# Rows as fp16 halves, turned by DMA transposes and scattered whole into each expert's region

## The chip, the cores and the metric

The kernel runs on one core of one Trainium2 chip. The metric is the device time of one execution in microseconds (us), as the median of several runs. The engines are PE (TensorE; PEld is its weight load), DVE (VectorE), ACT (ScalarE), POOL (GpSimd) and SP (SyncE, which here only issues DMAs).

## The reference

8192 tokens of 512 numbers are normalised, and from the result come an attention branch and a mixture of experts; the output is x + attention * silu(experts). The attention runs over the 16 heads of one token, with a causal mask over them, and its second einsum names the weights' index and the values' index apart, so each output is the sum of a softmax's weights times the sum of the values over the heads; the kernel computes just that.

```python
xn = _layernorm(x, axis=-1)                                  # (2, 4096, 512)
qkv = jnp.einsum('bsm,mhd->bshd', xn, Wqkv) + bqkv           # 16 heads of 96 = 3 x 32
q, k, v = jnp.split(qkv, 3, axis=-1)
attn = _flash_attention(q, k, v, use_causal_mask=True)         # within: 'hqk,hvd->hqd'
s = jnp.einsum('bshd,hdm->bsm', attn, Wout) + bout
logits = jnp.dot(xf, w_gate)                                 # 8 experts
top_logits, top_idx = jax.lax.top_k(logits, 2)
weights = jax.nn.softmax(top_logits, axis=-1)
h0 = jax.lax.ragged_dot(sorted_x, wi_0, group_sizes)         # 512 -> 256
h1 = jax.lax.ragged_dot(sorted_x, wi_1, group_sizes)
out_sorted = jax.lax.ragged_dot(jax.nn.silu(h0) * h1, wo, group_sizes)
x = x + s * _silu(out)
```

## The kernel before, in words

Products are made from fp16 or fp32r halves: a value is split into a high and a low part, and hi*hi, hi*lo and lo*hi are added. Four parts run one after another, each a block in which every engine has its own program and waits on semaphores.

`prepare` loads and splits the weights, builds the mask and constants, and fills `lists` with zeros.

`attend_and_route` goes over 64 tiles of 128 tokens, in NB = 8 batches u of T = 8 steps s; a step works on several tiles at different lags. For tile i = 8u + s: SP loads x into one of two buffers `xs`; DVE takes the statistics (L607 to L610); POOL computes rstd by a power (L463); DVE normalises (L620). SP stores the rows to `xn_rows` in DRAM (fp32). PE turns the tile with four transposes (L758), ACT and DVE make the halves `xT_hi` (L493) and `xT_lo` (L625), and PE multiplies with wk, wq and the side weights (L730 to L732) two steps later, after a bias product (L126). DVE turns k and q (L638), ACT spreads k into `k_diag` (L505, two buffers), PE makes scores (L770) four steps after the tile's first, and DVE and ACT make the softmax sums (L615 to L630). In the steps 1 to 4 of the next batch DVE chooses the two experts of each token and gives each a place (L587 to L597). POOL then scatters the token's number, four bytes, into `lists` at that place (L455), in parts spread over the steps 5 to 7 and 0 to 2. In step 3 POOL also makes an all-reduce for an expert's weights (L467). On POOL everything is in program order, the power of a step first. After the loop DVE builds tables of which expert and which rows each of 136 slot tiles has.

`experts` goes over the 136 tiles: SP loads the tile's list (L850), POOL gathers the rows (L868), PE turns them (L973), ACT and DVE split them (L884, L919), PE multiplies up (L956 to L958), ACT and DVE make tanh, gate and inter (L901, L930, L934), PE turns inter (L986) and multiplies down (L998 to L1002), and SP stores (L854).

`combine` gathers each token's two expert rows, mixes them, makes the attention output and writes the result.

Of the kernel before, what the change touches and what calls it, by code (L numbers as in the profile page):

```python
# [40 lines left out]
P = 128  # L41
# [9 lines left out]
REGION = TOKENS  # L51
# [71 lines left out]
def add_bias(bank, sb, tensor, n):  # L123

    rows = slice(GROUP * n, GROUP * n + 2)
    tensor.matmul(bank[:], sb["ones_r"][rows], sb["biases"][rows], start=True, stop=False)  # L126
# [11 lines left out]
def prepare(nc, dram, sb, banks):  # L138

    with ExitStack() as own:  # L140
# [12 lines left out]
        zeros = t("zeros", [P, EXPERTS * REGION // P], I32)  # L153
# [3 lines left out]
        rowno, rowf = t("rowno", [P, 2], I32), t("rowf", [P, 3], F32)  # L157
        second = t("second", [P, BLOCKS, 2], F32)
# [7 lines left out]
        stored = sem("prep_stored")  # L166

        ZEROED = 7
        with nc.Block() as block:
            @block.sync  # L170
            def _(sp):
# [10 lines left out]
                sp.wait_ge(consts, ZEROED)  # L182
                sp.dma_start(dram["lists"].rearrange("(p n) o -> p (n o)", p=P), zeros[:]).then_inc(stored, 16)
                sp.wait_ge(stored, 16)

            @block.gpsimd
            def _(pool):
# [5 lines left out]
                g.memset(sb["mask"][:], 0.0).then_inc(consts, 1)  # L193
                g.memset(onesf[:], 1.0).then_inc(consts, 1)
                g.memset(zeros[:], 0).then_inc(consts, 1)
                g.iota(rowno[:], pattern=[[0, 2]], base=0, channel_multiplier=1).then_inc(rows_ready, 1)
                g.iota(second[:], pattern=[[0, BLOCKS], [HEADS, 2]], base=0, channel_multiplier=0,
# [8 lines left out]
                g.iota(sb["token"][:], pattern=[[P, TILES]], base=0, channel_multiplier=1)  # L206
# [8 lines left out]
                for b in range(GROUPS):  # L215
# [4 lines left out]
                    pool.wait_ge(consts, n + 1)  # L220
                    first = part[:, :, 0:HEADS]
                    g.affine_select(out=first, in_=first, compare_op=ALU.is_ge, fill=MASKED, base=HEADS - 1,
                                    pattern=[[0, BLOCKS], [0, HEADS]], channel_multiplier=-1).then_inc(consts, 1)
                    n += 2
# [14 lines left out]
            def _(dve):  # L239
# [3 lines left out]
                st.did(v.tensor_copy(sb["ones_r"][:], onesf[:]))  # L243

                dve.wait_ge(rows_ready, 2)
                st.did(v.tensor_scalar(rowno[:, 0:1], rowno[:, 0:1], GROUP - 1, None, ALU.bitwise_and))
                st.did(v.tensor_scalar(rowno[:, 1:2], rowno[:, 1:2], HEADS, None, ALU.bitwise_and)); st.wait()
# [67 lines left out]
def attend_and_route(nc, dram, sb, banks):  # L315
# [8 lines left out]
    with ExitStack() as own:  # L324
# [63 lines left out]

        T = ROUTE_TILES
        NB = TILES // T  # L390
        BANK_XS = banks[0:2]
        BANK_Q, BANK_K, BANK_S, BANK_SIDE, BANK_RANK = banks[2:7]


# [917 lines left out]
```

## Time and profile before

| | |
|---|---|
| Median of 3 runs | 1721.06 us (1719.71 to 1721.52) |
| Profiled execution | 1723.78 us, its span 1721.3 us |
| Granted clock of PE, mean | 0.94 |
| PE busy | 1466.7 us (85%) |
| DVE busy | 1054.2 us (61%) |
| ACT busy | 667.2 us (39%) |
| POOL busy | 546.5 us (32%) |

The span in 40 slices of 43 us each; a digit is the busy share in tenths, DMA the share of the 16 DMA engines:

```profile
PE   0798787887788888804999999999999998999998
DVE  5588575866676767661444444444444444899999
PEclk9999898989889989956999999999999998999999
DMA  2233535363535454302433344433443333687786
```

The first 17 slices are the preparation and the attention loop, the 18th is nearly empty for PE (the change to the experts), slices 19 to 33 are the experts, the rest is combine. Matmuls are pipelined and their ends are modelled, so the distance from one start to the next tells the pace of PE, not the duration of one.

### The profile page before, as it was taken

To read this page: it belongs to the slowest core of one execution; us is meant where nothing else is said; L and a number is where in the kernel's file an instruction comes from. 1 tells how busy PE (TensorE), PEld (TensorE's weight loads), DVE (VectorE), ACT (ScalarE), POOL (GpSimd) and SP (SyncE) were. 2 spreads that over 40 slices of the span, in tenths; PEclk is the share of its full clock that TensorE was granted. 3 is DMA by queue.
4 is the path that set the end of the run, shared out by engine and by line. 5 is a ranking of instruction groups with operands and counts; after the bars stand their busy time and mean duration, and the time that the engine had idled before them with its cause. 6 is when DMAs were issued, how large, how long until landed. Compare 5 with 4: busy or idle time off the path is not lost. (4 is left out here: it accounts for less than half of the span.)

```text
span 1721.3 us, 32020 instructions
## 1 busy us (share of the span) xinstructions
PE 1466.7 (85%) x9221; PEld 893.2 (52%) x9285; DVE 1054.2 (61%) x2000; ACT 667.2 (39%) x1141; POOL 546.5 (32%) x568
## 2 busy tenths in 40 slices
PE   0798787887788888804999999999999998999998
PEld 0354343444444444402666666666666665667675
DVE  5588575866676767661444444444444444899999
ACT  1354343443434343401444444444444442444443
POOL 2112313131414140431112211122111222788886
PEclk9999898989889989956999999999999998999999
DMA  2233535363535454302433344433443333687786
GB/s 103 87 104 51 60 65 59 73 65 63 63 71 60 74 57 77 37 1 68 118 114 110 110 112 118 112 110 110 113 117 112 110 110 125 216 262 256 255 263 226
DMA packets 115023, 190.05 MB, mean 110 GB/s; under 512 B 35281, under 2 KB 43473, under 8 KB 114993
## 3 DMA queue, kind: packets, MB, share of 16 engines
q1 hardware_dynamic: 79152, 107.80, 23.3%
q0 software_dynamic: 25216, 69.30, 15.5%
q10 hardware_dynamic: 10624, 12.58, 6.6%
q8 instruction: 15, 0.25, 0.1%
q14 instruction: 16, 0.12, 0.0%
HBM read 120.08 MB, written 69.53 MB: 110 GB/s over the span
## 5 line engine op out<-in xcount | busy, mean ns | idle before, releaser
L868 POOL DMA_INDIRECT xg<-xn_rows_scratch,rows x136 | 128.9, 948 | 520.4 <-PE psum L973 473.5
L505 ACT ACTIVATE k_diag<-k_turned,qk_inv 32x512 f32<-32x512 f32 x256 | 184.0, 719 | 199.1 <-DVE k_turned L638 174.5
L956 PE MATMUL psum<-wi_hi,xgT_hi 128*128 x544 | 206.9, 380 | 0.3 <-issue 0.3
L957 PE MATMUL psum<-wi_lo,xgT_hi 128*128 x544 | 206.7, 380 | 0.0
L958 PE MATMUL psum<-wi_hi,xgT_lo 128*128 x544 | 206.7, 380 | 0.0
L930 DVE SCALAR_TENSOR_TENSOR gated<-th,psum 128x256 f32<-128x256 f32 x136 | 57.3, 422 | 227.9 <-ACT th L901 227.9
L919 DVE TENSOR_TENSOR xgT_lo<-psum,xgT_hi 128x512 f16<-128x512 f32 x136 | 94.1, 692 | 124.1 <-ACT xgT_hi L884 124.1
L463 POOL TENSOR_TENSOR rstd<-rstd,minus_half 128x1 f32<-128x1 f32 x64 | 36.3, 567 | 420.0 <-DVE rstd L610 352.1
L758 PE MATMUL psum<-ident,xs 128*128 128x128 f32 x256 | 47.3, 314 | 124.7 <-DVE xs L620 124.2
L884 ACT ACTIVATE xgT_hi<-psum 128x512 f16<-128x512 f32 x136 | 81.2, 597 | 182.2 <-PE psum L973 182.2
L455 POOL DMA_INDIRECT lists_scratch<-number,place x128 | 128.4, 1003 | 47.6 <-issue 39.0
L973 PE MATMUL psum<-ident,xg 128*128 128x128 f32 x544 | 84.0, 277 | 61.0 <-DMA xg<-xn_rows_scratch,rows 60.9
L998 PE MATMUL psum<-wo_hi,iT_hi 128*128 x272 | 132.3, 486 | 1.1 <-ACT iT_hi L890 1.1
L901 ACT ACTIVATE th<-psum,half_inv 128x256 f32<-128x256 f32 x136 | 64.6, 475 | 155.9 <-PE psum L958 154.3
L126 PE MATMUL psum<-biases,ones_r 2*128 2x512 f32 x192 | 97.7, 509 | 16.2 <-issue 10.7
L770 PE MATMUL psum<-k_diag,q_turned 128*32 128x128 f32 x2048 | 88.0, 314 | 27.3 <-issue 20.0
L973 PEld LDWEIGHTS psum<-ident,xg 128*128 128x128 f32 x544 | 66.0, 141 | 86.9 <-DMA xg<-xn_rows_scratch,rows 61.4
L1226 PE MATMUL psum<-wout_hi,hT_hi 128*128 128x512 f32 x256 | 109.2, 427 | 0.0
L1002 PE MATMUL psum<-wo_hi,iT_lo 128*128 x272 | 107.1, 394 | 0.0
L1000 PE MATMUL psum<-wo_lo,iT_hi 128*128 x272 | 107.0, 394 | 0.0
L730 PE MATMUL psum<-wk_hi,xT_hi 128*128 128x512 f16 x256 | 104.4, 408 | 0.0
L498 ACT ACTIVATE weight<-weight 128x512 f32<-128x512 f32 x64 | 40.2, 629 | 164.9 <-DVE weight L617 160.1
(214 smaller groups left out, 3349.4 us busy)
## 6 DMA issues: line engine op xcount, KB each, us to landing
expert_rows_scratch<-e_out SPq DMA_DIRECT2D x136, 256.0 KB, 3.2
xs<-in_x_rows SPq DMA_DIRECT2D x64, 256.0 KB
xn_rows_scratch<-xs SPq DMA_DIRECT2D x64, 256.0 KB
xr<-in_x_rows SPq DMA_DIRECT2D x64, 256.0 KB
out<-final SPq DMA_DIRECT2D x64, 256.0 KB
raw<-in_wi ACTq DMA_DIRECT2D x16, 512.0 KB
raw<-in_wo ACTq DMA_DIRECT2D x8, 512.0 KB
rows<-lists_scratch SPq DMA_DIRECT2D x136, 0.5 KB, 2.0
```

Of the source, the lines that this page charges most:

```text
L455: pool.indirect_dma_start(dram["lists"], IndirectOffsetOnAxis(place[:, k, j:j + 1], 0), number[:, j:j + 1], None).then_inc(scattered, 16)
L505: last = a.activation(k_diag[s % 2][part, :, group, :], k_turned[part, :].rearrange("p (b c) -> p b c", c=GROUP), ACT.Copy, scale=sb["qk_i ...
L730: m.matmul(out, xT_hi[par][:, k, :], weights_hi[:, k, :], start=start and k == 0, stop=False)
L868: pool.indirect_dma_start(xg[s][:], None, dram["xn_rows"], IndirectOffsetOnAxis(rows[s][:, 0:1], 0)).then_inc(gathered[s], 16)
L956: m.matmul(banks[2 + o][:], xT_hi[o][:, k, :], weights("wi_hi", e, k), start=k == 0, stop=False)
L957: m.matmul(banks[2 + o][:], xT_hi[o][:, k, :], weights("wi_lo", e, k), start=False, stop=False)
L958: last = m.matmul(banks[2 + o][:], xT_lo[o][:, k, :], weights("wi_hi", e, k), start=False, stop=k == KD - 1)
L973: last = m.transpose(banks[s][:, P * k:P * k + P], xg[s][:, P * k:P * k + P], sb["ident"][:])
L998: m.matmul(banks[6 + s][:], iT_hi[s][:, k, :], weights("wo_hi", e_down, k), start=k == 0, stop=False)
L1000: m.matmul(banks[6 + s][:], iT_hi[s][:, k, :], weights("wo_lo", e_down, k), start=False, stop=False)
L1002: last = m.matmul(banks[6 + s][:], iT_lo[s][:, k, :], weights("wo_hi", e_down, k), start=False, stop=k == KF - 1)
L1226: m.matmul(out[:], hT_hi[b][:, c, :], w_hi[:, c, :], start=False, stop=False)
```

## The change

The rows are kept as two fp16 halves. ACT and DVE make them from the normalised rows in SBUF (`rows_hl`: high half, low half), SP turns them with one DMA transpose per tile into `xT`, and stores them as they are to `xn_rows` (fp16, 1024 numbers a row). There is no transpose on PE and no copy out of PSUM for them. Places are filled with whole rows: SP loads a tile of `xn_rows` back into `sorted_rows` (two buffers) and POOL scatters it twice into `sorted`, once for each of the two experts of a token. `lists` is gone. Eight more scatters of zeros pad the regions at the end. In the experts SP loads each tile by one DMA transpose from `sorted` into one of four `xgT`. `k_diag` has one buffer in place of two, and its use waits for the scores of the tile before. DVE's stream transposes write without a stride, and those who read q and k do it with one. The bias product takes all 128 rows of `biases`, picked by `bias_rows`.

```diff
+        SENT = {5: (0,), 6: (1,), 7: (2,), 0: (3,), 1: (4,), 2: (5,), 3: (6, 7)}
+        def sent(u, s):
+            v = u - 1 if s >= 5 else u - 2
+            return [(v, j) for j in SENT.get(s, ()) if in_range(v, NB)]
...
             def _(sp):
+                def send(v, j):
+                    b = j % 2
+                    after(sp, scattered[b], 32 * (T // 2 * v + j // 2))
+                    sp.wait_ge(xn_out[b], 16 * (T // 2 * v + j // 2 + 1))
+                    sp.sem_inc(sp_gate, 1)
+                    sp.dma_start(sorted_rows[b][:], dram["xn_rows"][bass.ds((T * v + j) * P, P), :]
+                                 ).then_inc(rows_in[b], 16)
...
                         if in_range(i, TILES):
-                            after(sp, turned, i - XBUFS + 1)
-                            after(sp, xn_out[b], 16 * before)
-                            sp.dma_start(xs[b][:], dram["x_rows"][bass.ds(i * P, P), :]).then_inc(x_in[b], 16)
...
+                            sp.wait_ge(lo_ready, i + 1)
+                            after(sp, side_done, i - XBUFS + 1)
+                            sp.dma_start_transpose(xT[b][:].rearrange("p o k t -> p (o k) t"),
+                                                   rows_hl[b][:].rearrange("p o n -> p (o n)")).then_inc(xT_in[b], 16)
+                            if in_range(i + XBUFS, TILES):
+                                load(i + XBUFS, b)
+                            sp.dma_start(dram["xn_rows"][bass.ds(i * P, P), :],
+                                         rows_hl[b][:].rearrange("p o n -> p (o n)")).then_inc(xn_out[b], 16)
+                        for v, j in sent(u, s):
+                            send(v, j)
...
             def _(pool):
+                def scatter(v, j):
+                    b = j % 2
+                    pool.wait_ge(place_ready, v + 1)
+                    pool.wait_ge(rows_in[b], 16 * (T // 2 * v + j // 2 + 1))
+                    pool.sem_inc(pool_gate, 1)
+                    for k in range(2):
+                        pool.indirect_dma_start(dram["sorted"], IndirectOffsetOnAxis(place[:, k, j:j + 1], 0),
+                                                sorted_rows[b][:], None).then_inc(scattered[b], 16)
...
+                        for v, j in sent(u, s):
+                            scatter(v, j)
...
+                for e in range(EXPERTS):
+                    pool.indirect_dma_start(dram["sorted"], IndirectOffsetOnAxis(pad_row[:, e:e + 1], 0),
+                                            sorted_rows[0][:], None).then_inc(padded, 16)
...
             def _(act):
+                            act.wait_ge(xn_ready, i + 1)
+                            a.activation(rows_hl[b][:, 0, :], xs[b][:], ACT.Copy).then_inc(hi_ready, 1)
...
-                            after(act, scores_done, i - 1)
+                            after(act, scores_done, i)
...
             def _(dve):
-                                v.transpose(turned_to.rearrange("p (t h) -> p h t", h=HEADS),
-                                            bank[:].rearrange("p (h d) -> p h d", h=HEADS)).then_inc(ready, 1)
+                                v.transpose(turned_to, bank[:]).then_inc(ready, 1)
+                        if in_range(i, TILES):
+                            dve.wait_ge(hi_ready, i + 1)
+                            v.tensor_tensor(rows_hl[b][:, 1, :], xs[b][:], rows_hl[b][:, 0, :], ALU.subtract
+                                            ).then_inc(lo_ready, 1)
...
             def _(pe):
-                            for k in range(KD):
-                                last = m.transpose(BANK_XS[par][:, P * k:P * k + P], xs[b][:, P * k:P * k + P],
-                                                   sb["ident"][:])
...
-                            pe.wait_ge(hi_ready, j + 1)
-                            pe.wait_ge(lo_ready, j + 1)
+                            pe.wait_ge(xT_in[par], 16 * (before + 1))
...
 def experts(nc, dram, sb, banks):
-                        after(sp, gathered[s], 16 * u)
+                        after(sp, up_done, j - 3)
...
-                        sp.dma_start(rows[s][:], dram["lists"][bass.ds(at, P), :]).then_inc(rows_in[s], 16)
+                        sp.dma_start_transpose(xT[s][:].rearrange("p o k t -> p (o k) t"),
+                                               dram["sorted"][bass.ds(at, P), :]).then_inc(gathered[s], 16)
...
-                        pool.indirect_dma_start(xg[s][:], None, dram["xn_rows"],
-                                                IndirectOffsetOnAxis(rows[s][:, 0:1], 0)).then_inc(gathered[s], 16)
...
-                        for k in range(KD):
-                            last = m.transpose(banks[s][:, P * k:P * k + P], xg[s][:, P * k:P * k + P], sb["ident"][:])
-                        last.then_inc(turned, 1)
```

## Rows read from the trace of the kernel before

**Rows 1.** Busy time by stretch (columns named in its head): loop, experts, combine.
```profile
core 0: us, PE busy (x) PEld busy (x) DVE busy (x) ACT busy (x) POOL busy (x), PEclk, DMA share, GB/s
45.00:703.00 658.00, 544.01 (x4603) 282.49 (x4663) 454.85 (x902) 270.26 (x380) 158.72 (x189) 0.91 0.45 69
...
800.00:1430.00 630.00, 629.39 (x3226) 404.22 (x3227) 266.34 (x537) 260.97 (x537) 126.92 (x134) 1.00 0.40 111
1460.00:1700.00 240.00, 227.85 (x992) 167.17 (x990) 232.53 (x361) 100.51 (x175) 196.16 (x160) 0.99 0.78 250
```

**Rows 2.** Timeline, PE, experts: start us, duration us, line, operation, tiles.
```profile
1004.05 0.58 PE L998 MATMUL psum<-wo_hi,iT_hi 128*128 x1
...
1005.62 0.60 PE L973 MATMUL psum<-ident,xg 128*128 128x128 f32 x4
1006.05 0.38 PE L956 MATMUL psum<-wi_hi,xgT_hi 128*128 x1
...
1008.67 0.58 PE L998 MATMUL psum<-wo_hi,iT_hi 128*128 x1
```

**Rows 3.** Timeline, PE, the experts' last tiles, where no new tile follows.
```profile
1429.11 0.58 PE L998 MATMUL psum<-wo_hi,iT_hi 128*128 x1
...
1433.31 0.59 PE L998 MATMUL psum<-wo_hi,iT_hi 128*128 x1
```

**Rows 4.** Timeline, PE, inside the attention loop.
```profile
310.12 0.64 PE L758 MATMUL psum<-ident,xs 128*128 128x128 f32 x4
310.90 1.08 PE L770 MATMUL psum<-k_diag,q_turned 128*32 128x128 f32 x32
```

**Rows 5.** The one line of the rstd power on POOL: count, duration ns, first and last start.
```profile
L463 POOL TENSOR_TENSOR rstd<-rstd,minus_half x64: 549/567/591, 45.1 to 702.9; 128x1 f32<-128x1 f32 x64
```

**Rows 6.** Timeline, POOL, one batch; in brackets idle before and its releaser.
```profile
316.42 0.57 POOL L463 TENSOR_TENSOR rstd<-rstd,minus_half 128x1 f32<-128x1 f32 x1 [7.08 <-DVE rstd L610]
...
330.83 0.59 POOL L463 TENSOR_TENSOR rstd<-rstd,minus_half 128x1 f32<-128x1 f32 x1 [7.47 <-issue]
...
347.18 0.57 POOL L463 TENSOR_TENSOR rstd<-rstd,minus_half 128x1 f32<-128x1 f32 x1 [2.74 <-DVE rstd L610]
347.94 1.05 POOL L455 DMA_INDIRECT lists_scratch<-number,place  x1 [0.20 <-issue]
349.29 0.96 POOL L455 DMA_INDIRECT lists_scratch<-number,place  x1 [0.30 <-issue]
...
355.09 0.57 POOL L463 TENSOR_TENSOR rstd<-rstd,minus_half 128x1 f32<-128x1 f32 x1 [3.57 <-DVE rstd L610]
```

**Rows 7.** Timeline, DVE, a tile of the loop, and a wait that came soon after.
```profile
348.33 0.54 DVE L620 TENSOR_SCALAR xs<-xs,mv,rstd 128x512 f32<-128x512 f32 x1
...
349.38 0.68 DVE L630 TENSOR_REDUCE total<-weight 128x16 f32<-128x512 f32 x1
...
350.88 1.01 DVE L638 STREAM_TRANSPOSE q_turned<-psum 128x512 f32<-128x512 f32 x1
...
371.13 0.69 DVE L607 BATCH_NORM_STATS2 stats<-xs 128x6 f32<-128x512 f32 x1 [11.34 <-DMA xs<-in_x_rows]
```

**Rows 8.** Timeline, SP's queue and DVE, the first loads of the loop.
```profile
33.86 0.82 SPq L420 DMA_DIRECT2D xs<-in_x_rows  x2
...
36.66 0.69 DVE L607 BATCH_NORM_STATS2 stats<-xs 128x6 f32<-128x512 f32 x1 [3.08 <-DMA xs<-in_x_rows]
```

**Rows 9.** DMA issues: tiles, queue, operation, count, KB each, us from issue to landing.
```profile
expert_rows_scratch<-e_out SPq DMA_DIRECT2D x136, 256.0 KB, 3.2
...
xg<-xn_rows_scratch,rows POOLq DMA_INDIRECT x136, 3.6
...
wi_hi<-in_wq SPq DMA_DIRECT2D x2, 512.0 KB, 5.9
```

**Rows 10.** Timeline, end of the attention stage and start of the experts.
```profile
742.89 0.16 DVE L597 CAST place<-i 128x8 int32<-128x8 f32 x1
...
787.79 0.23 DVE L912 TENSOR_SCALAR half_inv<-inv_of 128x136 f32<-128x136 f32 x1 [25.96 <-PEq L411]
...
797.21 1.12 PE L973 MATMUL psum<-ident,xg 128*128 128x128 f32 x4 [60.52 <-DMA xg<-xn_rows_scratch,rows]
```

More of the change, by code:

```diff
@@ L219, in _ @@
                                     pattern=[[0, BLOCKS], [-1, 2 * HEADS]], channel_multiplier=1).then_inc(consts, 1)
[L220 to L224, printed above, removed]
+                    n += 1
                 pool.wait_ge(consts, n)
@@ L250, in _ @@
                 st.did(v.tensor_copy(rowf[:, 2:3], rowno[:, 1:2])); st.wait()
-                st.did(v.tensor_scalar(sb["same_token"][:], second[:], rowf[:, 2:3], None, ALU.is_equal))
+                st.did(v.tensor_scalar(sb["same_token"][:], second[:], rowf[:, 2:3], None, ALU.is_equal)); st.wait()
+                st.did(v.tensor_scalar(second[:], sb["same_token"][:], 1.0, -MASKED, ALU.subtract, ALU.mult)); st.wait()
+                dve.wait_ge(consts, ZEROED + 3 + GROUPS)
+                by_head = sb["mask"][:].rearrange("p b (h t) -> p (b h) t", t=2)
+                st.did(v.tensor_tensor(by_head, by_head, second[:, 0:1, :].to_broadcast([P, BLOCKS * HEADS, 2]), ALU.add))
                 dve.wait_ge(bias_in, 64)
@@ L501, in body @@
                             act.wait_ge(kt_ready, i + 1)
-                            after(act, scores_done, i - 1)
+                            after(act, scores_done, i)
                             for group in range(GROUPS):
                                 part = slice(GROUP * group, GROUP * group + GROUP)
-                                last = a.activation(k_diag[s % 2][part, :, group, :],
-                                                    k_turned[part, :].rearrange("p (b c) -> p b c", c=GROUP), ACT.Copy,
+                                last = a.activation(k_diag[part, :, group, :],
+                                                    by_token(k_turned[part, :]), ACT.Copy,
                                                     scale=sb["qk_inv"][part])
@@ L701, in _ @@
                 st.did(v.tensor_tensor(begin[:], tile_no[:], begin[:], ALU.subtract)); st.wait()
[L702 removed]
+                st.did(v.tensor_scalar(begin[:], begin[:], float(P), None, ALU.mult)); st.wait()
                 st.did(v.scalar_tensor_tensor(out=row_of[:], in0=of_tile[:], scalar=float(REGION), in1=begin[:],
@@ L805, in experts @@
         half_inv, half_inv2 = t("half_inv", [P, SLOT_TILES], F32), t("half_inv2", [P, SLOT_TILES], F32)
-        rows = two("rows", [P, 1], I32)
-        xg = two("xg", [P, D], F32)
-        xT_hi, xT_lo = two("xgT_hi", [P, KD, P], F16), two("xgT_lo", [P, KD, P], F16)
+        xT = [t(f"xgT{i}", [P, 2, KD, P], F16) for i in range(4)]
         th, gated, inter = two("th", [P, FF], F32), two("gated", [P, FF], F32), two("inter", [P, FF], F32)
@@ L816, in experts @@
         tables_ready = sem("tables_ready")
-        rows_in = [sem("rows_in0"), sem("rows_in1")]
-        gathered = [sem("gathered0"), sem("gathered1")]
+        gathered = [sem(f"gathered{i}") for i in range(4)]
         stored = [sem("e_stored0"), sem("e_stored1")]
-        turned, hi_ready, lo_ready = sem("e_turned"), sem("e_hi_ready"), sem("e_lo_ready")
         up_done, th_ready, inter_ready = sem("up_done"), sem("th_ready"), sem("inter_ready")
```

232 lines of the change are left out of this document (106 added, 126 removed).

## The prediction

> **What bounds the kernel now.** I read the busy times by stretch first, because the three stages have different limits. In the combine stage DVE is busy 232.5 of 240 us, so DVE sets it; in the experts stage PE is busy 629.4 of 630 us at granted clock 1.00; in the attention loop PE is busy 544 of 658 us and DVE 455, so neither fills it and waits do the rest [rows 1]. The second view is the timeline of PE in the experts: one tile runs from 1004.05 to 1008.67, 4.62 us, of which the four transposes of the gathered rows hold PE from 5.62 to 6.05, 0.43 us [rows 2]. The third is POOL's timeline in the attention loop. Each tile needs one tiny power on POOL (line 463) before DVE can normalise the rows. Usually that is early: 347.18 to 355.09, 7.9 us a tile. Once in eight tiles an all-reduce stands behind it, and the next power starts 14.4 us later (316.42 to 330.83), not 8 [rows 6]. The fourth is DVE's wait of 11.34 us for a load of x, right after two POOL scatters of four-byte numbers [rows 7]; the loop's 63 distances from power to power sum to 657.8 us, 10.4 each [rows 5].
>
> **Experts: what is removed.** PE loses the four transposes, ACT the high half, DVE the low half. The trace already holds tiles without a transpose: at the stage's end no new tile follows, and L998 goes from 1429.11 to 1433.31, 4.20 us [rows 3]. So the late thing after the transposes, the chain tanh, gate, inter, leaves 4.20 us a tile, 0.42 to 0.43 less. 136 tiles give -58 us. It needs one DMA transpose of 256 KB and one 256 KB store in each 4.2 us. I price bytes by the combine stage: 250 GB/s, 1.05 us for 256 KB [rows 1]; a transposing transfer has no row. Its lower bound is the plain 1.05 us, its upper one the 5.9 us in which a transfer of twice the bytes landed [rows 9]; I take 1.05, since a gather of 2 KB rows landed in 3.6 us beside 3.2 for a plain store [rows 9], so that odd row addresses cost little. SP's part fits: four buffers let it start three tiles ahead, and its issue of two loads took 0.82 us [rows 8]. The start of the stage loses a chain of list load, gather, transposes and halves: from 787.79 to 797.21 for the first transpose [rows 10], and as an estimate 2.5 us more for PE's four transposes and the two halves; a load of the row number, an issue of 1 us and 2.8 us to landing [rows 8] take about 5 in all. -7 us.
>
> **Attention loop: what is removed.** PE's four transposes (0.78 us to the next group [rows 4]) and a shorter bias product take about 1 us off PE's tile. It is worth nothing where PE waits. The four-byte scatters go, and with them perhaps waits such as the 11.34 us; my sum has no such wait any more.
>
> **Attention loop: the wait that is added, and who queues behind it.** In one step s, SP waits for lo_ready of tile s (the last thing DVE makes of it), then issues the transpose, the load of x, the store of xn_rows, and last the load of an older tile's sorted_rows. POOL in the same step s computes the power of s, then waits for that load (rows_in), issues two scatters, and only then comes to the power of s+1. DVE's normalisation of s+1 waits for that power, and lo_ready of s+1 for the normalisation. This is a closed lap through four engines, and the order is the diff's own: before, POOL's scatters waited for nothing that SP did. One lap:
> - POOL's power 0.57 [rows 5].
> - DVE from xs to the low half: these passes, in another order, run from 348.33 to 351.89, 3.56 us [rows 7]. The two stream transposes lose their strided pattern; at the 0.68 of another pass of 512 elements [rows 7] instead of 1.03 that is 0.7 less: 2.9.
> - SP and DMA. The issue of the transpose has no row: between 0.41 (half of 0.82 [rows 8]) and some 3 us, over twice POOL's 1.35 for a scatter of 128 descriptors [rows 6], as an estimate. I take 1.0, near POOL's 1.35, because both spell out many descriptors. Then four transfers of 256 KB follow one another on SP's queue, 4 x 1.05 = 4.2. A lone load lands 2.8 us after issue (33.86 to 36.66 [rows 8]), of which 2.8 - 1.05 - 0.4 = 1.35 is fixed. Sum 6.55. Lower bound: four issues that overlap fully, 3 x 0.4 + 2.8 = 4.0.
> - POOL: two scatters at 1.35 (347.94 to 349.29) and 0.2 before the first [rows 6]: 2.9.
>
> Sum 12.9 us; with the lower bound 10.4. PE's and DVE's own work of a tile, under the 7.9 us that a tile without a stall takes today [rows 6], is inside it, even if PE, granted 0.91 on average in the loop now [rows 1], loses some clock in longer idle stretches.
>
> **How many laps.** Sends begin in the second batch at its sixth step. Of 63 distances 38 hold one send, 6 hold two sends and the all-reduce, 2 the all-reduce alone, 17 neither. The six cost 14.4 + 4 x 1.27 = 19.5 us (four scatters behind the all-reduce; 1.27 is 0.96 and 0.30 of idle), the two 14.4, the seventeen 7.9 [rows 6]. 38 x 12.9 + 6 x 19.5 + 2 x 14.4 + 17 x 7.9 = 490 + 117 + 29 + 134 = 770, against 657.8 now: **+112 us**. With 10.4 us laps 675, +17.
>
> **The tail.** Now the experts start 44.9 us after the last places (742.89 to 787.79 [rows 10]). Then a pair of buffers carries each tile: load 3.2, two scatters 2.7, landing 3.6 [rows 8, 9], 9.5 for two tiles, 4.7 each; eight tiles with the first loads already in, 34; then landing 3.6, eight scatters of padding at 1.27 (10.2), landing 3.6, and as an estimate 1.5 to the next block: 53. **+8 us**; if loads and landings overlap fully, 38, -7. DVE's tables run beside it, as now. The start saves one of two memsets of k_diag on POOL ahead of the first power, as an estimate -2. Single k_diag: ACT now waits until the scores of the tile before are done; PE's products of the next tile hide its four copies, so nothing. The moved mask and bias rows cost DVE some small operations while the weights load: nothing. Combine: PE's bias product is shorter, DVE sets the pace: nothing.
>
> **Sum.** 1721.3 + 112 - 58 - 7 + 8 - 2 = 1774; with 2.5 us outside the span 1777, and the profiled execution (1723.8) stands 2.7 above the median of the three runs, so 1774 for the median. I say 1775.
>
> **A page weighed against the rows.** The rows have 256 KB in 1.05 us. The Trainium skill, VectorE: DVE Perf Modes, section on the three transpose paths, gives 1309 ns for one 128x128 crossbar transpose of 2-byte elements; a tile here is eight of these, 10.5 us if they ran one by one, and by that the sum would be about 3130 us. Its page DMA: Bandwidth & Descriptors (other measured facts) gives 261 GB/s for the transposing DMA with a broken middle dimension, which is the 1.05 us again. No row here decides between them.
>
> **Rivals.**
> 1. *The lap is short (faster), 0.20.* The four transfers overlap and the transpose is issued like a load: lap 10.4, loop +17, tail -7, rest as above: 1721 + 17 - 58 - 7 - 7 - 2 = 1664. It decides at a lap of 11.5 us, where gains and losses meet. For it: the DMA share is only 0.45 in the loop. Against it: one ring of SP, and the transpose is the first on it.
> 2. *The transpose itself is slow, 0.17.* If it holds the queue for 6 us (the 5.9 above), a lap grows by 5 (+188) and an expert tile becomes 6 + 1.05 = 7.05 instead of 4.20 (+388): about 2350. The experts begin to suffer above 4.20 - 1.05 = 3.15 us a transpose. For it: nothing in this trace turns elements on their way, and the 11.34 us wait [rows 7] came while four-byte pieces were in the queues. Against it: no row.
> 3. *The experts gain nothing, 0.08.* The transposes collide with the stores just enough to hold 4.6 us a tile: 1833.
> 4. *Forecast as summed, slower by some per cent, 0.55*: 1735 to 1930, the upper end with an issue of 3 us (38 x 2 = 76) and a transfer of 3 us (38 x 2 = 76).
>
> **Range and chances.** 1665 to 1980 takes in the forecast, rival 3 and most of rival 1, and leaves out rival 2 and a little below. What a measurement can tell from no change is about 0.2%. Faster: rival 1 and a little, 0.21; same 0.03; slower 0.76.
>
> **What would show it.** POOL's power: if the lap holds, its distances are 12 to 14 us in send steps, 19 to 20 at the all-reduce, under 9 at the fifth step of a batch, and the waits name DVE xs waiting for POOL rstd, POOL's scatters for the DMA of sorted_rows. The landing time of the sorted_rows load should be over 4 us from its issue. PE in the experts: L998 to L998 4.20 us; a wait of PE for the DMA of xgT would be rival 2 or 3. The prediction is wrong if PE or DVE is busy without gaps in the loop, if a DMA transpose takes over 3 us, or if scatters of 2 KB rows take POOL much more than 1.3 us each.

## The result and the profile after

The changed kernel takes 1820.63 us (median of 8 runs, 1817.36 to 1823.27), the kernel before 1721.76 us (8 runs, 1717.69 to 1729.31): ratio 1.0567, interval 1.0545 to 1.0588. It is slower by 5.7%. 1775 with a range of 1665 to 1980 was predicted. The profiled execution took 1823.79 us, its span is 1822.0 us, 100.7 more than before.

Where the 100.7 us are, from the starts of marked instructions:

| stretch | before | after | difference | predicted |
|---|---|---|---|---|
| start to first power | 45.1 | 42.6 | -2.5 | -2 |
| loop, 63 distances from power to power | 657.8 | 824.6 | +166.8 | +112 |
| last power to last places | 40.0 | 36.7 | -3.3 | 0 (not named) |
| tail: last places to the experts' first instruction | 44.9 | 50.2 | +5.3 | +8 |
| experts with their start | 650.6 | 585.3 | -65.3 | -65 |
| combine | 282.9 | 282.6 | -0.3 | 0 |

One term was mis-sized beyond a few us, the loop. Busy times of the changed kernel by stretch (the columns are those of [rows 1]): the loop's first 695 us, the experts, the combine stage.

```profile
core 0: us, PE busy (x) PEld busy (x) DVE busy (x) ACT busy (x) POOL busy (x), PEclk, DMA share, GB/s
...
45.00:740.00 695.00, 468.25 (x3774) 231.56 (x3826) 362.06 (x773) 325.11 (x325) 127.86 (x146) 0.82 0.42 122
...
990.00:1520.00 530.00, 530.00 (x2517) 306.88 (x2516) 167.14 (x378) 168.86 (x377) 0.00 (x0) 1.00 0.48 124
1560.00:1800.00 240.00, 213.63 (x992) 167.26 (x991) 232.88 (x361) 100.12 (x174) 195.92 (x159) 0.99 0.78 249
```

In the loop PE is busy in 468 of 695 us, 67%, where it was 83% [rows 1], and DVE in 52%: both engines wait more. The granted clock fell to 0.82 from 0.91. In the experts PE is still busy without a gap at 1.00, and DVE still sets the combine stage.

Who waits for whom in the loop, us 100 to 740 (us in total, times, the longest):

```profile
DVE xs L662 <- POOL rstd L496: 280.7, 36, 16.2
...
POOL sorted_scratch L488 <- DMA sorted_rows<-xn_rows_scratch: 216.2, 23, 11.7
PE psum L125 <- DVE k_turned L674: 205.1, 38, 16.4
```

These are the waits that the prediction named: DVE for the power, POOL's scatter for the load of sorted_rows. Together they are one closed lap: each step's power waits for the scatters of the step before, these for SP's load (the send), this for `lo_ready` of that step, and this for its power. The power's line by itself (count, shortest, median and longest in ns, first and last start), and from the page's costliest groups ACT's copies into `k_diag` (busy us, mean ns of one):

```profile
L496 POOL TENSOR_TENSOR rstd<-rstd,minus_half x64: 547/567/589, 42.6 to 867.2; 128x1 f32<-128x1 f32 x64
L496 POOLq MODIFY_POOL_CONFIG  x16: 32/34/83, 69.0 to 826.0; - x16
```

```profile
L546 ACT ACTIVATE k_diag<-k_turned,qk_inv 32x512 f32<-32x512 f32 x256 | 297.3, 1161 | 60.8 <-DVE k_turned L674 28.1
```

POOL's timeline, first at an all-reduce, then one ordinary lap, then the start of wo_lo a tile later (start us, duration us; in brackets idle before and its releaser):

```profile
353.27 0.58 POOL L496 TENSOR_TENSOR rstd<-rstd,minus_half 128x1 f32<-128x1 f32 x1
359.80 0.38 POOL L500 PARTITION_ALL_REDUCE e_mxa<-e_mx  x1 [5.95 <-issue]
364.71 1.20 POOL L488 DMA_INDIRECT sorted_scratch<-sorted_rows,place  x1 [4.53 <-DMA sorted_rows<-xn_rows_scratch]
...
368.74 0.96 POOL L488 DMA_INDIRECT sorted_scratch<-sorted_rows,place  x1 [0.30 <-issue]
376.93 0.59 POOL L496 TENSOR_TENSOR rstd<-rstd,minus_half 128x1 f32<-128x1 f32 x1 [7.23 <-issue]
...
399.53 0.57 POOL L496 TENSOR_TENSOR rstd<-rstd,minus_half 128x1 f32<-128x1 f32 x1
410.40 1.04 POOL L488 DMA_INDIRECT sorted_scratch<-sorted_rows,place  x1 [10.30 <-issue]
...
412.73 0.57 POOL L496 TENSOR_TENSOR rstd<-rstd,minus_half 128x1 f32<-128x1 f32 x1
...
426.72 2.33 POOL L503 TENSOR_TENSOR wo_lo<-raw,wo_hi 128x1024 f32 x1
```

The same lap on DVE, with the pass of line 662 of the tile before (385.91, its power at 384.75) and of a tile later, beside POOL's wo_lo (426.77):

```profile
385.91 0.54 DVE L662 TENSOR_SCALAR xs<-xs,mv,rstd 128x512 f32<-128x512 f32 x1
...
400.13 0.55 DVE L662 TENSOR_SCALAR xs<-xs,mv,rstd 128x512 f32<-128x512 f32 x1 [5.83 <-POOL rstd L496]
...
401.82 0.67 DVE L674 STREAM_TRANSPOSE q_turned<-psum 128x512 f32<-128x512 f32 x1
402.42 0.65 DVE L677 TENSOR_TENSOR rows_hl<-xs,rows_hl 128x512 f16<-128x512 f32 x1
...
426.77 2.57 DVE L662 TENSOR_SCALAR xs<-xs,mv,rstd 128x512 f32<-128x512 f32 x1 [8.00 <-POOL rstd L496]
```

and on SP's queue:

```profile
403.24 1.24 SPq L456 DMA_TRANSPOSE xT<-rows_hl  x1
404.69 0.41 SPq L434 DMA_DIRECT2D xs<-in_x_rows  x1
405.32 0.36 SPq L460 DMA_DIRECT2D xn_rows_scratch<-rows_hl  x1
406.08 0.34 SPq L445 DMA_DIRECT2D sorted_rows<-xn_rows_scratch  x1
```

The lap reads: power 399.53, DVE's passes 400.13 to 403.07, transpose issued 403.24, x load 404.69, store 405.32, send 406.08, scatters 410.40 and 411.74, next power 412.73. That is 13.2 us: 0.6 to xs, 2.9 of DVE's passes (as I had taken), 0.2 to the first issue, 2.84 from that to the send, 4.3 from the send to the scatter that waited for it, 2.3 for two scatters (2.9 taken). SP and DMA together take 403.24 to 410.40, 7.16 instead of 6.55.

The transfers, us from issue to landing:

```profile
DMA packets 311616, 258.88 MB, mean 142 GB/s; under 512 B 223808, under 2 KB 232000, under 8 KB 311584
...
sorted_rows<-xn_rows_scratch SPq DMA_DIRECT2D x64, 256.0 KB, 3.5
...
xgT<-sorted_scratch SPq DMA_TRANSPOSE x136, 3.3
...
xT<-rows_hl SPq DMA_TRANSPOSE x64, 3.1
```

The experts' pace, and the change of stage:

```profile
903.86 0.16 DVE L639 CAST place<-i 128x8 int32<-128x8 f32 x1
...
954.09 0.23 DVE L927 TENSOR_SCALAR half_inv<-inv_of 128x136 f32<-128x136 f32 x1 [31.02 <-PEq L430]
...
960.81 0.61 PE L967 MATMUL psum<-wi_hi,xgT 128*128 x1 [64.21 <-DMA xgT<-sorted_scratch]
...
1201.45 0.58 PE L1002 MATMUL psum<-wo_hi,iT_hi 128*128 x1
...
1205.66 0.58 PE L1002 MATMUL psum<-wo_hi,iT_hi 128*128 x1
```

A tile of the experts takes 4.21 us (1201.45 to 1205.66), against 4.62 [rows 2]; 4.20 was predicted from [rows 3]. The stage's first product starts 6.7 us after 954.09; before, even the first transpose came 9.4 after [rows 10].

### The profile page after: what moved, and what is told of

The parts are those of the page before. It is cut to its first block and busy times, and to the rows that moved or that the text cites. A ratio compares the mean times of both kernels' runs of the same rounds, so it can differ in the third digit from the quotient of the medians.

```text
span 1822.0 us, 29386 instructions
## 1 busy us (share of the span) xinstructions
PE 1386.7 (76%) x8421; PEld 801.4 (44%) x8485; DVE 932.7 (51%) x1875; ACT 701.1 (38%) x1005; POOL 423.4 (23%) x430
## 2 busy tenths in 40 slices
DMA packets 311616, 258.88 MB, mean 142 GB/s; under 512 B 223808, under 2 KB 232000, under 8 KB 311584
## 3 DMA queue, kind: packets, MB, share of 16 engines
q10 hardware_dynamic: 10624, 12.58, 2.1%
## 5 line engine op out<-in xcount | busy, mean ns | idle before, releaser
L546 ACT ACTIVATE k_diag<-k_turned,qk_inv 32x512 f32<-32x512 f32 x256 | 297.3, 1161 | 60.8 <-DVE k_turned L674 28.1
L125 PE MATMUL psum<-biases,bias_rows 128*128 128x512 f32 x128 | 82.5, 645 | 306.8 <-DVE k_turned L674 258.2
L967 PE MATMUL psum<-wi_hi,xgT 128*128 x544 | 208.5, 383 | 64.2 <-DMA xgT<-sorted_scratch 64.2
L488 POOL DMA_INDIRECT sorted_scratch<-sorted_rows,place x128 | 130.2, 1017 | 480.0 <-DMA sorted_rows<-xn_rows_scratch 282.1
L968 PE MATMUL psum<-wi_lo,xgT 128*128 x544 | 207.2, 381 | 0.0
L969 PE MATMUL psum<-wi_hi,xgT 128*128 x544 | 207.1, 381 | 0.0
L905 ACT ACTIVATE iT_hi<-psum 128x256 fp32r<-128x256 f32 x136 | 52.1, 383 | 236.8 <-PE psum L990 236.8
L1002 PE MATMUL psum<-wo_hi,iT_hi 128*128 x272 | 132.4, 487 | 1.1 <-ACT iT_hi L905 1.1
L772 PE MATMUL psum<-wk_hi,xT 128*128 128x512 f16 x256 | 133.0, 519 | 0.0
L935 DVE TENSOR_TENSOR iT_lo<-psum,iT_hi 128x256 fp32r<-128x256 f32 x136 | 57.7, 425 | 141.6 <-ACT iT_hi L905 141.6
L773 PE MATMUL psum<-wk_lo,xT 128*128 128x512 f16 x256 | 129.8, 507 | 0.0
L774 PE MATMUL psum<-wk_hi,xT 128*128 128x512 f16 x256 | 127.6, 499 | 0.0
L967 PEld LDWEIGHTS psum<-wi_hi,xgT 128*128 128x128 f16 x544 | 53.1, 98 | 133.9 <-issue 102.1
```

The source lines that it names most:

```text
L125: tensor.matmul(bank[:], sb["bias_rows"][n][:], sb["biases"][:], start=True, stop=False)
L488: pool.indirect_dma_start(dram["sorted"], IndirectOffsetOnAxis(place[:, k, j:j + 1], 0), sorted_rows[b][:], None).then_inc(scattered[b], 16)
L546: last = a.activation(k_diag[part, :, group, :], by_token(k_turned[part, :]), ACT.Copy, scale=sb["qk_inv"][part])
L772: m.matmul(out, xT[par][:, 0, k, :], weights_hi[:, k, :], start=start and k == 0, stop=False)
L773: m.matmul(out, xT[par][:, 0, k, :], weights_lo[:, k, :], start=False, stop=False)
L774: last = m.matmul(out, xT[par][:, 1, k, :], weights_hi[:, k, :], start=False, stop=k == KD - 1)
```

## The experiments

Two theories stood at first. **Order**: the loss is the closed lap, SP's send behind `lo_ready` of a tile and the next power on POOL behind the scatter that waits for the send; loosen any link and the loss goes. **Costs**: the loss is in what a tile now costs, the DMA transpose, POOL's scatters of 2 KB rows, ACT's strided copies, and stays wherever they are put. The kernel before ran on each chip beside the experiments, at 1740.81 us (e1, e2, e3, e5) and 1716.55 us (e4, e6, e7, e8); ratios are to that one. They differ from chip to chip by more than the changed kernels do: e1 and e6 take the same time, at ratios of 0.913 and 0.925. So the loop is compared in us, by its 63 distances in the profiled execution; the profiled spans of the changed kernel and of e1 to e7 without their loops agree within 5 us (994 to 999).

| | kernel | us | ratio to before (interval) | loop |
|---|---|---|---|---|
| | before | 1721.76 | 1 | 657.8 |
| | after | 1820.63 | 1.057 (1.055 to 1.059) | 824.6 |
| e1 | load a step earlier | 1587.68 | 0.913 (0.907 to 0.919) | 591.9 |
| e2 | scatter a step later | 1605.99 | 0.923 (0.919 to 0.928) | 605.4 |
| e3 | send first in the step | 1685.63 | 0.968 (0.963 to 0.974) | 686.9 |
| e4 | k read without stride | 1818.98 | 1.059 (1.056 to 1.063) | 817.4 |
| e5 | plain copy for the transpose | 1789.96 | 1.028 (1.022 to 1.034) | 791.7 |
| e6 | e1 and e4 | 1588.95 | 0.925 (0.921 to 0.929) | 589.6 |
| e7 | e1, maximum on PE | 1512.12 | 0.882 (0.879 to 0.885) | 511.9 |
| e8 | before, no scatters of lists | 1601.72 | 0.933 (0.929 to 0.936) | 565.3 |

**e1. The load goes a step ahead of the scatter.** All parts of the change stay; SP only issues each send one step sooner, behind the stores of the step before.

```diff
+        LOADED = {4: (0,), 5: (1,), 6: (2,), 7: (3,), 0: (4,), 1: (5,), 2: (6, 7)}
+        def loaded(u, s):
+            v = u - 1 if s >= 4 else u - 2
+            return [(v, j) for j in LOADED.get(s, ()) if in_range(v, NB)]
...
-                        for v, j in sent(u, s):
+                        for v, j in loaded(u, s):
                             send(v, j)
```

> SP issues the load of sorted_rows one step before POOL scatters it; everything else as changed. Theory L (the lap SP load, POOL scatter, POOL power, DVE, SP is what the loop costs): the load has landed when POOL comes to it, the 38 distances between powers of 13.8 us fall to DVE's own 8 to 9, the six of 23.6 to about 19.5: 38 x 5.3 + 6 x 4 = 225 us less, about 1600 us (1560 to 1650). Theory K (the loop is slow because ACT now needs 4.7 us a tile for a k_diag that has one buffer, and PE runs at the lower clock): nothing changes, 1800 to 1840 us.

Measured: loop 591.9 us, 232.7 less. Its waits, us 100 to 640:

```profile
POOL rstd L503 <- DVE rstd L659: 92.3, 29, 9.0
...
POOL sorted_scratch L495 <- DMA sorted_rows<-xn_rows_scratch: 87.4, 19, 7.8
DVE xs L669 <- POOL rstd L503: 83.6, 17, 11.1
```

DVE's wait for the power falls from 280.7 to 83.6 us, and what the power waits for is now DVE's statistics (92.3 us), as before the change. POOL's scatters still wait for the load at times (87.4 us in 19 times), but the circle back to the load is now two steps long. The transposes, the scatters of whole rows and ACT's strided copies are all still there. So the order made the loss, and the costs theory is left with what e5 and e4 can find. 233 us is more than the 167 that the loop had lost: the loop is now shorter than that of the kernel before. e8 says why.

**e2. The other end of the same link.** POOL scatters a step later, SP is as in the change.

```diff
+                LATE = {6: (0,), 7: (1,), 0: (2,), 1: (3,), 2: (4,), 3: (5,), 4: (6, 7)}
+                def late(u, s):
+                    v = u - 1 if s >= 6 else u - 2
+                    return [(v, j) for j in LATE.get(s, ()) if in_range(v, NB)]
...
-                        for v, j in sent(u, s):
+                        for v, j in late(u, s):
                             scatter(v, j)
```

> The same lap cut at another edge: SP as changed, POOL scatters what SP loaded in the step before, so that the next power comes ahead of the wait. Theory L: distances as in the kernel with the earlier load, but the last four scatters of a batch now come in step 4, where DVE waits for them before it writes new places: about 5 us in each of 6 batches, so 1600 + 30 = 1630 us (1590 to 1680). Theory K: 1800 to 1840 us.

Measured: loop 605.4, 219 less, 13.5 short of e1. One batch of POOL's timeline, and the wait that e1 does not have:

```profile
290.13 0.38 POOL L507 PARTITION_ALL_REDUCE e_mxa<-e_mx  x1 [5.98 <-issue]
290.70 1.20 POOL L495 DMA_INDIRECT sorted_scratch<-sorted_rows,place  x1 [0.20 <-issue]
...
300.75 0.59 POOL L503 TENSOR_TENSOR rstd<-rstd,minus_half 128x1 f32<-128x1 f32 x1 [7.60 <-issue]
...
314.29 0.57 POOL L503 TENSOR_TENSOR rstd<-rstd,minus_half 128x1 f32<-128x1 f32 x1 [7.50 <-DVE rstd L659]
```

```profile
DVE tmp L641 <- DMA sorted_scratch<-sorted_rows,place: 35.1, 6, 6.2
```

Two results. Where the link is cut does not matter, that it is cut does. And DVE's `place` of the next batch now waits for the last scatters (35.1 us in six times), since they read it: the step from 300.75 to 314.29 took 13.5 us for an ordinary tile's 7.9. That is the price of the later end against e1's earlier one.

**e3. A shorter lap, still closed.** In each step the send stands ahead of the transpose, the load of x and the store.

```diff
                             sp.wait_ge(lo_ready, i + 1)
+                        for v, j in sent(u, s):
+                            send(v, j)
+                        if in_range(i, TILES):
                             after(sp, side_done, i - XBUFS + 1)
...
                                          rows_hl[b][:].rearrange("p o n -> p (o n)")).then_inc(xn_out[b], 16)
-                        for v, j in sent(u, s):
-                            send(v, j)
```

> The load of sorted_rows stays in its step and behind the wait for lo_ready, but goes ahead of the transpose, the load of x and the store. Theory L: the lap stays and gets shorter by what SP issues ahead of the load, 403.24 to 406.08 = 2.84 us, in 38 + 6 places: 125 us less, about 1697 us (1670 to 1720); if the transfers ahead in the queue count too, up to 1 us more per lap, down to 1655. Theory K: 1800 to 1840 us.

Measured: loop 686.9 (42.4 to 729.3), 137.7 less, over the 44 steps with a send 3.1 us each. A step with one send takes 9.5 to 12.2 us from the third batch on. The 2.84 us of issues ahead of the send account for most of it. From the send's issue to the scatter that waits for it the median is 3.6 us, where it is 4.4 in the changed kernel: the three transfers ahead of it in the queue cost the load 0.8 us. The two savings make 3.6, and 3.1 came. The lap is shorter and still decides.

**e5. What the transpose costs by itself.** The transpose of the loop becomes a plain copy of the same 256 KB, in the order of the change.

```diff
-                            sp.dma_start_transpose(xT[b][:].rearrange("p o k t -> p (o k) t"),
-                                                   rows_hl[b][:].rearrange("p o n -> p (o n)")).then_inc(xT_in[b], 16)
+                            sp.dma_start(xT[b][:].rearrange("p o k t -> p (o k t)"),
+                                         rows_hl[b][:].rearrange("p o n -> p (o n)")).then_inc(xT_in[b], 16)
```

> In the loop the DMA transpose is a plain DMA of the same 256 KB (the numbers are not turned, so what follows is computed from other numbers). Theory L: the issue falls from 1.24 to about 0.4 us, 0.84 x 44 = 37 us less, and if the crossbar holds the queue longer than a plain transfer by up to 0.7 us, up to 31 more: 1753 to 1784 us. Theory K: 1815 to 1825 us. A rival of the prediction (the transpose itself is slow) would give over 100 us less.

Measured: loop 791.7, 32.9 less, 4 short of the least saving that was expected (37); the time, 1789.96 us, lies 6 above the expected range. The issue on SP's queue and the landing:

```profile
401.99 0.48 SPq L456 DMA_DIRECT2D xT<-rows_hl  x1
```

```profile
xT<-rows_hl SPq DMA_DIRECT2D x64, 256.0 KB, 2.3
```

The issue takes 0.48 instead of 1.24 us. 44 steps with a send times 0.76 are 33.4 us, about the loop's whole difference. The landing falls by 0.8 (3.1 to 2.3), again about the issue. So no delay beyond the dearer issue shows. The two ratios (1.028 and 1.057) would give some 50 us in place of 33; they come from two chips, and which figure is nearer is not decided. Either rules out rival 2 in the loop, which asked for over 100, and leaves the transpose a small part of the loss.

**e4. ACT's strided copies.** A copy into `k_diag` takes 1161 ns where it took 719 before the change, because it reads `k_turned` at every 16th number; four of them per tile are 1.8 us. Here ACT reads the same number of elements in a row.

```diff
-                                                    by_token(k_turned[part, :]), ACT.Copy,
+                                                    k_turned[part, :].rearrange("p (b c) -> p b c", c=GROUP), ACT.Copy,
```

> ACT reads k_turned without the stride when it fills k_diag, all else as changed (the scores then pair other numbers, at the same cost). ACT's four copies should go from 4.7 us a tile back to the 2.9 of before. Theory L: ACT is off the lap, nothing changes, within 5 us of the changed kernel. Theory K (ACT's longer copies and the one buffer cost the time): 1.8 us in each of 64 tiles, 115 us less, about 1705 us.

```profile
L546 ACT ACTIVATE k_diag<-k_turned,qk_inv 32x512 f32<-32x512 f32 x210 | 150.9, 718 | 53.1 <-PE psum L803 28.3 <-DVE k_turned L674 22.8
```

These are the copies of the stretch 45 to 740. Measured: 718 ns a copy, the loop 817.4, 7 less of 825, and the whole time 1818.98 against 1820.63 us. The lap has no place for these copies, so 113 us less work on ACT (297.3 to 183.9 over all 256 copies) are worth almost nothing.

**e6. The same with the lap gone.** Does ACT come next once the order is mended?

```diff
+        LOADED = {4: (0,), 5: (1,), 6: (2,), 7: (3,), 0: (4,), 1: (5,), 2: (6, 7)}
...
-                                                    by_token(k_turned[part, :]), ACT.Copy,
+                                                    k_turned[part, :].rearrange("p (b c) -> p b c", c=GROUP), ACT.Copy,
```

> The earlier load together with ACT's read without the stride (scores of other pairs, same cost). Now that the lap is gone, ACT's 4.7 us could be next: ACT waits for PE's scores and DVE for ACT's weights 38 us in the stretch 100 to 600. Theory L with this addition: 10 to 40 us less than the 1588 of the earlier load alone. If DVE's own work and the all-reduce step are all that is left: within 5 us of it.

Measured: loop 589.6 against 591.9 of e1. I had leaned to 10 to 40 us and was wrong: ACT is not next either. What e1 and e6 still have is the all-reduce step, some 19 us.

**e7. The all-reduce goes as well.** POOL's maximum over 128 partitions becomes a spread on DVE, a product with the identity on PE and a maximum on DVE.

```diff
-                        if s == 3 and in_range(u, EXPERTS):
-                            pool.wait_ge(mx_ready, u + 1)
-                            g.partition_all_reduce(mxa[:], mx[:], P, REDUCE_MAX).then_inc(mxa_ready, 1)
...
+                            v.tensor_scalar(mx_wide[:], sb["ident"][:], 0.0, mx[:, 0:1], ALU.mult, ALU.add
+                                            ).then_inc(mx_ready, 1)
...
+                            st.did(v.tensor_reduce(mxa[:], ps_mx, AX, ALU.max)); st.wait()
...
+                        if s == 3 and in_range(u, EXPERTS):
+                            pe.wait_ge(mx_ready, u + 1)
+                            m.matmul(ps_mx, mx_wide[:], sb["ident"][:], start=True, stop=True).then_inc(mxa_ready, 1)
```

> The earlier load, and the maximum over the partitions is made by PE (a product of the widened maxima with the identity) and DVE instead of POOL's all-reduce. The one distance per batch of 19.3 us (14.1 in the first two batches) has in it two gaps of 6 to 7 us around the all-reduce. Without it, four scatters (5.1) stand between two powers and DVE's own 8 to 9.5 us decide: 6 x 10 + 2 x 5 = 70 us less than 1588, about 1515 us (1500 to 1540). If the gaps were not the all-reduce's: no change.

Measured: 1512.12 us, ratio 0.882, the best of all versions and 12% below the kernel before. The step that held the all-reduce, with its four scatters:

```profile
260.65 0.57 POOL L504 TENSOR_TENSOR rstd<-rstd,minus_half 128x1 f32<-128x1 f32 x1 [1.91 <-DVE rstd L656]
...
269.09 0.57 POOL L504 TENSOR_TENSOR rstd<-rstd,minus_half 128x1 f32<-128x1 f32 x1
```

It takes 8.4 us (260.65 to 269.09), where e1 took 19.0 to 19.6 with four scatters. The loop falls by 80.0 to 511.9 (by 77.7 against e6, on the same chip), 8.1 a distance, and PE's granted clock over the first 455 us of the loop is 0.99, where e1 has 0.92 and the change 0.82. So eight all-reduces whose records last 0.38 us each had cost 10 us each.

**e8. Why e1 beats the kernel before: what the change had really removed.** The kernel before, with its scatters of four-byte numbers left out, and nothing else. It leaves out the filling of the lists, so its result is not the reference's, and the experts gather one and the same row in every place.

```diff
-                        pool.indirect_dma_start(dram["lists"], IndirectOffsetOnAxis(place[:, k, j:j + 1], 0),
-                                                number[:, j:j + 1], None).then_inc(scattered, 16)
+                        pool.sem_inc(scattered, 16)
```

> The kernel before, but POOL's 128 scatters of four-byte numbers are left out (the lists stay zero, so the experts gather row 0 in every place, at a like cost). If these scatters hold up the loads and stores of SP: the distances of 17 to 23 us between the powers of the eighth and first step fall to 8 to 10, and some of 10 to 16 too, 80 to 120 us less in the loop, and the 44.9 us tail falls to about 20: 1600 to 1650 us in all. If another transfer (the 512 KB of wo) holds them up: only the tail gets shorter, about 1700 us.

```profile
xs<-in_x_rows SPq DMA_DIRECT2D x64, 256.0 KB, 2.6
xn_rows_scratch<-xs SPq DMA_DIRECT2D x64, 256.0 KB, 2.0
```

```profile
647.72 0.16 DVE L596 CAST place<-i 128x8 int32<-128x8 f32 x1
...
667.21 0.23 DVE L911 TENSOR_SCALAR half_inv<-inv_of 128x136 f32<-128x136 f32 x1 [0.54 <-PEq L411]
```

Measured: loop 565.3, 92.5 less than before, and the tail 19.5 us (647.72 to 667.21) instead of 44.9. The distances of 17 to 23 us, which the kernel before has from the last power of a batch to the first of the next, are gone; they are 7.4 to 8.3 now, though the 512 KB load of wo, the expectation's rival, is still made. The wait of 11.34 us [rows 7] was one of many; in the kernel before (us 100 to 700) the waits of DVE's statistics for the load of x, and the issue of the load that DVE waited 11.34 us for, are

```profile
DVE stats L607 <- DMA xs<-in_x_rows: 75.8, 14, 14.0
```

```profile
359.21 0.34 SPq L420 DMA_DIRECT2D xs<-in_x_rows  x1
```

DVE had this load at 371.13, 11.9 us after its issue; in e8 loads of x land 2.6 us after theirs. Of the 92.5 us only a part can be POOL's own time, since the power waits for DVE's statistics, not for POOL, in both; what the scatters held up was above all the transfers of other queues. The Trainium skill, DMA: Bandwidth & Descriptors, on issuing engines, says that DMAs of different engines share the same 16 DMA engines and interleave; the rows agree in that one queue's pieces slow another's. In the loop these engines are busy for a share of 0.45 at 69 GB/s [rows 1], and in e8 (us 45 to 611) for 0.24 at 80 GB/s. Over the whole kernel the packets of SP's queue, 107.80 MB both times, take 23.3% of 1721 us before and 19.9% of 1600 in e8, those of ACT's queue, 12.58 MB both times, 6.6% and 2.4%. So the transfers of the other queues themselves lasted longer; by what in the DMA engines or the memory the four-byte pieces held them up was not measured. The removal was worth up to 92 us in the loop, and my sum had it only in passing.

## Why the prediction was right, and where its size was off

**What bounds the kernel now**: right. The experts went by PE, combine by DVE, and the loop by waits.

**Experts, -58 and -7**: -65.3 in sum. From the first L998 to the last tile's, 135 tiles, it is 628.8 us before and 568.2 after (L1002), -60.6; from the stage's start to that first product 20.1 and 15.5, -4.6. One part missed by 2.6 us, the other by 2.4 in the opposite direction: that the sum came out to the microsecond is luck, that it is near is not. The pace of 4.20 us read from the stage's last tiles [rows 3] held at 4.21: a place where the trace already shows the work without the part to be removed is worth more than a sum of pieces. The stage's DMA share rose from 0.40 [rows 1] to only 0.48 with both transfers of 256 KB per tile, and rival 3 did not come.

**The wait that is added**: the mechanism was right in each link, and e1, e2 and e3 show it by cutting it at one end, at the other, and shortening it. Its size was off. Measured are 523.6 + 141.8 + 28.9 + 130.3 = 824.6, against the 490, 117, 29 and 134 of the forecast; two terms were too small:
- *The ordinary lap, 13.78 instead of 12.9, +33.* The plainest laps are near the forecast: the 19 in a batch's third, seventh and eighth step are 13.1 us in the mean. But the split of SP's and DMA's 6.55 us was wrong, and it came out near in part by luck. Ahead of the send stand not 1.0 but 2.84 us, since the transpose's issue of 1.24 and two more issues follow one another; and the transfers ahead do not add 1.05 each, 3.15 in all, but 0.8 (e3). The other three of the six kinds of step with one send are longer. From a batch's first power to its second it is 15.3 us (6 times, +14 over 12.9): there DVE's pass of line 662 takes 2.57 us instead of 0.55, beside POOL's wo_lo of 2.33 (both in the fences above). In the first step with a send it is 14.4 us (7 times, +10): its power comes early, two other passes stand ahead of line 662 on DVE, and xs starts 1.16 us after the power (384.75 to 385.91) where the plain lap has 0.60; the passes from there to the low half then take 3.68 us instead of 2.94 (385.91 to 389.59), with two short waits for ACT and PE among them. The second step of a batch has 13.7 (6 times, +5), of which the cause was not tried.
- *The step with two sends and the all-reduce, 23.6 instead of 19.5, +25.* The 14.4 of [rows 6] with four scatters on top was right for a step whose loads have landed: e1 has 19.0 to 19.6. The two gaps around the all-reduce are in it, 5.95 us idle before it (353.27 to 359.80) and 7.23 us before the next power (369.70 to 376.93). What the forecast put at nothing here is the lap's own wait: between the gaps POOL waits 4.53 us for the landing of the send, as in every step. The second gap stands before a power, not before the scatter that follows the all-reduce: in e2 a scatter comes 0.20 us after the all-reduce, and the power 7.60 after the scatters.

**What the prediction named as removed**: the four-byte scatters "and with them perhaps waits". I gave them no number. e8 gives one, 92 us in the loop. It is hardly a part of the miss, since the lap is longer than either pace, but without it the kernel before looks as if it had nothing to win but the experts' 65 us. With the lap cut the change is 153 us faster than before on the same chip (e1), with the all-reduce replaced too 204 (e7).

**The tail, +8**: measured +5.3. In the kernel before without scatters it is 19.5 us (e8), so four-byte scatters had cost 25; if the rest is alike, whole-row scatters, padding and landings cost 31.

**What the sum did not have**: ACT's copies from `k_turned` became longer, 719 to 1161 ns, by the stride that the change puts on its readers. The prediction said nothing of it; e4 shows that it cost 7 us of the loop at most.

**The signs**: distances of 12.1 to 15.4 us in steps with one send and 7.4 to 7.9 in the fifth step of the batches with sends came as named, as did the waits and POOL's price of a scatter (0.96 to 1.20 us); at the all-reduce they are 22.9 to 24.1, not 19 to 20. Two signs came out against the forecast. The load of sorted_rows lands 3.5 us after its issue in the median, not over 4: the transfers overlap more than the forecast had it. And a DMA transpose takes 3.1 to 3.3 us from issue to landing, over the 3 us at which the prediction called itself wrong. That sign was badly put: a plain copy in its place takes 2.3 us from issue to landing (e5), so this time does not tell how long a transpose holds a queue, which is what rival 2 needed.

**The pages weighed**: by the Trainium skill, VectorE: DVE Perf Modes, the three transpose paths (1309 ns for one 128x128, eight of them one by one), a transpose would take 10.5 us, an estimate; here 256 KB land 3.1 to 3.3 us after issue, and one per 4.21 us goes along with a store of as much. The measurement decides: the figure does not add up over the eight blocks of a transfer. By the 261 GB/s of the Trainium skill's page DMA: Bandwidth & Descriptors (other measured facts) the transfer would take 1.0 us, an estimate, about as a plain one; e5 agrees, for the transpose's landing is longer by about its issue and no more.

**Rivals**: rival 1 (a lap of 10.4) fell, though the transfers do overlap: the issues stand one behind the other, and from the first issue to the scatter it is 7.16 us, not 4.0. Rival 2 fell in the loop by e5, and in the experts by the pace, 4.21 us a tile with one transpose in each. Rival 3 fell at 4.21 us.

**Still open**: why POOL stands idle 6 to 7 us before and after an all-reduce. The trace has records of a configuration change at the all-reduce and at the power (MODIFY_POOL_CONFIG, 16 of each for eight all-reduces) and no other reason; e7 has none at its power and no gap, which points to them without proving it. Why the second step of a batch is longer, and what part of the lap's landing of 3.6 us (e3) could be saved, was not tried. What remains in e7 (8.1 us a distance) is not divided further.

## What to carry to other kernels

Before moving a load behind "this tile is ready" in one queue and its use ahead of "next tile may start" in another, walk the circle: if the next tile's readiness stands behind the use, the issues and the whole landing time are in every lap, and the remedy is one step of distance, not a faster transfer. Such a change must be judged after the order is mended: the same edits were worth +5.7% with the lap and -8.7% without it (e1). A stall that a change removes should be priced by leaving the operation out of the kernel before, even where its own engine is idle.

## What the runs showed of the hardware

- A DMA transpose of 256 KB of two-byte numbers is issued in 1.24 us on SP's queue (a plain one in 0.34 to 0.48) and lands after 3.1 to 3.3 us (plain 2.3 in e5). A load of 256 KB with three such transfers issued ahead of it on its queue is used 4.4 us after its issue, issued ahead of them 3.6 (e3). The packets under 512 B of the whole kernel rose from 35281 to 223808, and yet the expert rows' store beside the transposes lands in 2.3 us, where it took 3.2 before.
- POOL scatters of 128 rows of 2 KB take 0.96 to 1.20 us, no more than those of four bytes; but while four-byte ones were under way a load of 256 KB on another queue was there 11.9 us after its issue, DVE waited up to 14.0 us for such loads, and leaving the four-byte ones out gave 92 us in the loop and loads that land in 2.6 us (e8).
- ACT's copy 32x512 that reads every 16th number, a step of 64 bytes, takes 1161 ns, in a row 718 (e4). The Trainium skill, SBUF — State Buffer, on the DMA port swizzle, has lines of 16 bytes and a penalty for each access that leaves its line; the two rows agree in direction. DVE's stream transpose 128x512, freed of its stride on the output, takes 0.67 us instead of 1.03.
- DVE's pass of 128x512 takes 2.57 us beside a POOL pass of 128x1024, otherwise 0.55. POOL's runs from 426.72 to 429.05, DVE's starts at 426.77 and ends at 429.34: it is done just after POOL is. The Trainium skill, SBUF — State Buffer, on the two separate sides, says that the port pair which the two engines share is locked for a whole instruction and the later one blocks, where the DVE pass is in a two-port mode or reads two SBUF inputs; these rows agree on the waiting, and which mode the pass has no row shows.
- An all-reduce on POOL, 0.38 us in its record, cost 10 us of the loop each time (e7).
